# A state-space scan on one core: who makes the closing products of a batch, and who makes the masked copies of B

**Trace summary.** The page is one execution under the profiler, slowest core; times in us unless marked ns, Lnnn a source line. Parts: engine busy times, 40 slices in busy tenths (PEclk is TensorE's granted clock), DMA queues, the critical chain, the costliest instruction groups (busy, mean ns, idle before and its releaser), DMA issues.

```text
span 682.6 us, 12896 instructions
## 1 busy us (share of the span) xinstructions
PE 546.2 (80%) x3447; PEld 405.4 (59%) x3448; DVE 508.9 (75%) x1205; ACT 338.5 (50%) x809; POOL 455.8 (67%) x551
## 2 busy tenths in 40 slices
PE   3598987689899899989876789890376999999990
PEld 2433335457576667767554456580345779999990
DVE  7647678999999989999997652234766776666664
ACT  1755768656566746556722334320474654444430
POOL 3205693989999989998987687787125653555450
PEclk9999998999999999999998789986587989999995
DMA  7998000010000000000300433546961121222206
GB/s 239 188 299 255 0 6 0 1 62 1 1 1 0 0 0 0 0 0 0 124 0 12 120 87 126 163 131 205 336 222 36 49 62 49 55 55 61 54 25 184
DMA packets 55018, 54.84 MB, mean 80 GB/s; under 512 B 7743, under 2 KB 44182, under 8 KB 53952
## 3 DMA queue, kind: packets, MB, share of 16 engines
q1 hardware_dynamic: 49584, 42.57, 20.8%
q0 software_dynamic: 5392, 11.76, 6.5%
HBM read 34.24 MB, written 21.12 MB: 81 GB/s over the span
## 4 chain that ended last, share of the span: by engine, by line
PE 43%; DVE 26%; POOL 11%; issue 9%; ACT 6%; DMA 3%; DVEq 1%; SPq 0%; ACTq 0%; POOLq 0%
DVE arena L507 9%; PE bank L1401 6%; PE bank L1388 6%; POOL expert_rows L1910 6%; PE bank L1038 5%; PE bank L1040 4%; PE bank L1007 4%; POOL bd L1845 3%; DVE arena L470 2%; PE bank L1079 2%; PE bank L977 2%; PE bank L1243 1%; DVE bn L313 1%; DVE hbuf L684 1%; PE bank L1025 1%
## 5 line engine op out<-in xcount | busy, mean ns | idle before, releaser
L507 DVE TENSOR_TENSOR_SCAN arena<-bank,arena 128x256 f32<-128x256 f32 x256 | 160.9, 666 | 6.9 <-issue 5.1
L1857 POOL TENSOR_TENSOR arena<-arena 128x256 f32<-128x256 f32 x128 | 100.1, 785 | 28.8 <-DVE arena L470 23.7
L1535 ACT ACTIVATE arena<-delta,nega 128x256 f32<-128x256 f32 (+1 forms) x256 | 108.0, 499 | 8.8 <-DVE delta L428 7.0
L1038 PE MATMUL bank<-bd,xnw 128*128 128x258 f32 x256 | 85.0, 414 | 23.4 <-DVE arena L507 19.2
L1960 POOL DMA_INDIRECT pair_rows<-w1b,xnT x48 | 50.4, 1049 | 58.0 <-DVE w1b L766 50.1
L1007 PE MATMUL bank<-arena,ident 128*128 128x256 f32 x256 | 78.4, 390 | 9.9 <-POOL arena L1857 6.4
L470 DVE SCALAR_TENSOR_TENSOR arena<-arena,inva,bank 128x256 f32<-128x256 f32 x192 | 82.5, 455 | 0.1
L1836 POOL TENSOR_TENSOR bd<-cfs,btok 128x258 f32<-128x258 f32 x128 | 77.4, 625 | 0.0
L1040 PE MATMUL bank<-bd,xnw 128*128 128x256 f32 x256 | 77.2, 383 | 0.0
L1038 PEld LDWEIGHTS bank<-bd,xnw 128*128 128x128 f32 x256 | 43.1, 191 | 49.5 <-DVE arena L507 24.9
L1518 ACT ACTIVATE hbuf<-bank,inva 128x256 f32<-128x256 f32 x64 | 26.8, 470 | 76.3 <-PE bank L1025 76.1
(11 more groups left out here) (291 smaller groups left out, 1082.6 us busy)
## 6 DMA issues: line engine op xcount, KB each, us to landing
expert_rows<-bd SPq DMA_DIRECT2D x8, 1024.0 KB, 9.7
xnT<-expert_rows SPq DMA_DIRECT2D x4, 1024.0 KB, 4.9
bd<-in_w SPq DMA_DIRECT2D x4, 1024.0 KB, 13.2
arena<-in_w SPq DMA_DIRECT2D x4, 1024.0 KB, 14.2
slots_in<-bd POOLq DMA_DIRECT2D x1, 3120.0 KB, 23.1
xnT<-slots_in SPq DMA_DIRECT2D x48, 65.0 KB, 1.8
xnw<-expert_rows SPq DMA_DIRECT2D x3, 1024.0 KB, 6.3
bd<-in_w SPq DMA_DIRECT2D x8, 256.0 KB, 4.0
```

What stands on the lines that cost most here:

```text
L507: m = V.tensor_tensor_scan(zb[:, s % 8, r, :], dw_bank(par, s)[:, r * L:(r + 1) * L], abar[:, s % 8, r, :], 0.0, ALU.add, ALU.mult)
L1038: pe.matmul(o[:, :, 0:P + 1], xT[:, par, 0, h * P:(h + 1) * P], bd[:, par, 0, 2 * n2:2 * n2 + 2, :], start=True, stop=False, skip_group_ch ...
L1535: m = nc.scalar.activation(abar[:, s % 8, r, :], delta[:, h, bass.ds(b * L, L)], ACT.Exp, scale=negs[:, h, n:n + 1])
L1857: nc.gpsimd.tensor_tensor(zb[:, s % 8, 0, :], zb[:, s % 8, 0, :], zb[:, s % 8, 1, :], ALU.add).then_inc(S["q_ready"], 1)
```

**Timings so far.**

- median of 3 runs: 685.23 us (685.01 to 686.56)
- the profiled execution: 684.48 us, its span 682.6 us
- busy: PE, VectorE, ScalarE, GpSimd: 546.2, 508.9, 338.5, 455.8 us
- VectorE's scans L507, products L470: 160.9 and 82.5 us
- GpSimd's adds L1857, products L1854, bd L1836: 100.1, 50.1 and 77.4 us
- ScalarE's exponentials L1535, rows of C L1518: 108.0 and 26.8 us
- granted clock of PE in the scan: 1.00 from 138 to 330 us

**Computes.**

```
xn = layernorm(x)
x = x + state_space(xn) + expert_choice_moe(xn)       # layer 0
xn = layernorm(x)
x = x + retention(xn) + top2_moe(xn)                  # layer 1

# state_space, D = 256 channels, N = 16 states
X_main = silu(causal_conv4(layernorm(X) @ W_up1.T))
delta, B, C = softplus / split of X_main @ W_ll.T + b_ll
A = -exp(A_log)                                       # (256, 16)
A_bar = exp(delta * A);  U = X_main * (A_bar - 1) / A * B
H[t] = A_bar[t] * H[t-1] + U[t];   Y[t] = sum_n C[t, n] * H[t, :, n]
Y = Y * silu(Xn @ W_up2.T);  out = X + Y @ W_down.T + b_down
```

**Patch.** It has two parts, and some renaming of semaphores.

Closing products. VectorE's `finish` for batches 0 to 6 becomes `y_less`, the one difference that reads bank 5. The product M * x (`b_terms`) goes to GpSimd, after the add of its step 0, and the product with the gate (`gated_y`) to GpSimd after the add of step 4. For batch 7 `finish` stays on VectorE.

Masked copies of B. GpSimd's `pro_bd` makes token half 1 for batch 0 only. From batch 1 on ScalarE makes half 1 in `half_bd`, one state at a time, as a copy of 128 x 128 scaled by a column of `btok`: for n2 = 0, 1, 2 in steps 13, 14, 15 of the batch before, for n2 = 3 to 7 in steps 0, 1, 2, 4 and 6 of its own. PE waits for `half_ready` besides `bd_ready`. ScalarE's `pro_b`, `pro_b2` and `pro_b3` come at step 11 instead of 10.

```diff
@@ VectorE
+            def y_less(b, par):
+
+                dve.wait_ge(S["by_ready"], b + 1)
+                dve.wait_ge(S["p_free"], b * 16 + (16 + 8))
+                yf = yg[:, par, :, :].rearrange("p h l -> p (h l)")
+                V.tensor_tensor(yf, bank[5][:, :], yf, ALU.subtract).then_inc(S["y_free"], 1)
...
                     if s == 4 and later(b, 1):
-                        finish(b - 1, 1 - par)
+                        y_less(b - 1, 1 - par)
...
             with dve.Fori(0, 3) as i:
-                link.loop(i, 4)
                 main(i * 2 + 1, 1)
                 main(i * 2 + 2, 0)
-            link.end(3)
@@ PE
                     if h == 0:
                         pe.wait_ge(S["bd_ready"], b * 8 + n2 + 1)
+                        pe.wait_ge(S["half_ready"], b * 8 + n2 + 1)
@@ ScalarE
+            def half_bd(b, par, n2):
+
+                if n2 == 0:
+                    act.wait_ge(S["pro_bte"], b + 1)
+                    if not (isinstance(b, int) and b < 2):
+                        act.wait_ge(S["dw_ready"], b * 16 - 16)
+                for n in (2 * n2, 2 * n2 + 1):
+                    m = nc.scalar.activation(bd[:, par, 1, n, 0:P], bid[:, 0:P], ACT.Copy, scale=btok[:, par, 1, n:n + 1])
+                m.then_inc(S["half_ready"], 1)
...
                     if s == 1 and not (isinstance(b, int) and b == 0):
                         scaled_row(b - 1, 3)
+                    if later(b, 1) and s in (0, 1, 2, 4, 6):
+                        half_bd(b, par, (0, 1, 2, 4, 6).index(s) + 3)
...
-                        if s == 10:
+                        if s == 11:
                             pro_b(b + 1, 1 - par)
                             pro_b2(b + 1, 1 - par)
                             pro_b3(b + 1, 1 - par)
+                        if s > 12:
+                            half_bd(b + 1, 1 - par, s - 13)
@@ GpSimd
-                for c in range(2):
-                    m = nc.gpsimd.tensor_tensor(bd[:, par, c, n, :], bid[:, None, :].broadcast_to([P, 2, P + 1]),
-                                                btok[:, par, c, n, None].broadcast_to([P, 2, P + 1]), ALU.mult)
-                m.then_inc(S["bd_ready"], 1)
+                nc.gpsimd.tensor_tensor(bd[:, par, 0, n, :], bid[:, None, :].broadcast_to([P, 2, P + 1]),
+                                        btok[:, par, 0, n, None].broadcast_to([P, 2, P + 1]), ALU.mult).then_inc(S["bd_ready"], 1)
+                if not later(b, 1):
+                    nc.gpsimd.tensor_tensor(bd[:, par, 1, n, :], bid[:, None, :].broadcast_to([P, 2, P + 1]),
+                                            btok[:, par, 1, n, None].broadcast_to([P, 2, P + 1]), ALU.mult).then_inc(S["half_ready"], 1)
+
+            def b_terms(b, par):
+
+                pool.wait_ge(S["m_evac"], b + 1)
+                if later(b, 2):
+                    pool.wait_ge(S["dn_ready"], b + 1)
+                pool.sem_inc(S["pool_past"], 1)
+                nc.gpsimd.tensor_tensor(yg[:, par, :, :], xm[:, :, bass.ds(b * L, L)], mcur[:, par, :, :], ALU.mult
+                                        ).then_inc(S["by_ready"], 1)
+
+            def gated_y(b, par):
+
+                pool.wait_ge(S["y_free"], b + 2)
+                pool.sem_inc(S["pool_past"], 1)
+                nc.gpsimd.tensor_tensor(yg[:, par, :, :], yg[:, par, :, :], gate[:, :, bass.ds(b * L, L)], ALU.mult
+                                        ).then_inc(S["yg_ready"], 1)
...
+                    if s == 0 and later(b, 1):
+                        b_terms(b - 1, 1 - par)
+                    if s == 4 and later(b, 1):
+                        gated_y(b - 1, 1 - par)
```

More of the change, by code:

```diff
@@ L255, in layer_pair @@
                  "ee abs_r exp_r sm_exp ln_r cnt_in cnt_out "
-                 "ld_w1 ld_b ld_bp wsel_ready scattered rows_at4 rows_at5 rows_at6 rows_at7 xT_ps xT_sb up_lo up_hi hT_lo hT_hi w1_sb turned_ps turned_sb y_ps y_sb "
+                 "ld_w1 ld_b ld_bp  scattered rows_at4 rows_at5 rows_at6 rows_at7 xT_ps xT_sb up_lo up_hi hT_lo hT_hi w1_sb turned_ps turned_sb y_ps y_sb "
                  "y_row0 y_row1 y_row2 y_row3 pair_in0 pair_in1 pair_in2 pair_in3 all_sum sum_out "
-                 "kv_ps kv_sb vs_sb parity_ready kd_ready st_ps st_sb qk_ps qk_sb qd_sb s_ready pm_ready r_ps r_free vm_zero gc_ready gsq_ready gv_ready groot rstd_ready rstd_x rstd_t rstd_sb o_ready gate_ps gate_sb gated").split()
+                 "kv_ps kv_sb vs_sb tables_ready half_ready by_ready kd_ready st_ps st_sb qk_ps qk_sb qd_sb s_ready pm_ready r_ps r_free gc_ready gsq_ready gv_ready groot rstd_ready rstd_x rstd_t rstd_sb o_ready gate_ps gate_sb gated").split()
         S = {n: sem(n) for n in names}
@@ L1293, in selected @@
                 pe.wait_ge(S["dve_done"], 10)
-                pe.wait_ge(S["wsel_ready"], 1)
+                pe.wait_ge(S["kd_ready"], 2)
                 pe.wait_ge(S["turned_sb"], 1)
@@ L1661, in _ @@
             m.then_inc(S["act_link"], 1)
-            act.wait_ge(S["vm_zero"], 1)
+            act.wait_ge(S["tables_ready"], 2)
             for b in range(NB):
@@ L1694, in ret_out @@
                 nc.scalar.activation(retT[:, bass.ds(b * L, L)], bank[6 + par][:, 0:L], ACT.Copy).then_inc(S["r_free"], 1)
-            act.wait_ge(S["parity_ready"], 1)
+            act.wait_ge(S["tables_ready"], 1)
             qk_out(0, 0)
@@ L1799, in _ @@
             link(nc.gpsimd.tensor_tensor(parity[:, :], colv[:, C_HEAD:C_HEAD + 4], colv[:, C_HEAD + 4:C_HEAD + 8], ALU.add))
-            nc.gpsimd.tensor_tensor(parity[:, 0:2], parity[:, 0:2], parity[:, 2:4], ALU.add).then_inc(S["parity_ready"], 1)
+            nc.gpsimd.tensor_tensor(parity[:, 0:2], parity[:, 0:2], parity[:, 2:4], ALU.add).then_inc(S["tables_ready"], 1)
             pool.wait_ge(S["norm_ready"], 4)
@@ L1922, in _ @@
             pool.wait_ge(S["added1"], 64 * (E0 // 2))
-            nc.gpsimd.memset(vmf, 0.0).then_inc(S["vm_zero"], 1)
+            nc.gpsimd.memset(vmf, 0.0).then_inc(S["tables_ready"], 1)
             pool.wait_ge(S["ld_late"], 22 * 16)
@@ L1935, in _ @@
             link(nc.gpsimd.tensor_tensor(sc[:, :, :], sc[:, :, :], mkb[:, :, :], ALU.mult))
-            pool.sem_inc(S["wsel_ready"], 1)
+            pool.wait_ge(S["kd_ready"], 1)
+            pool.sem_inc(S["kd_ready"], 1)
             pool.wait_ge(S["dve_done"], 10)
```

**Estimate beforehand.** VectorE was taken to set the pace, GpSimd and PE close behind. Of 14.4 us removed, waits for PE left 9.0 over seven batches: 684.48 - 9.0 = 675.5 profiled, 676.2 as a median, range 671.5 to 682.0.

**Effect.** New time over old: 0.9894, so faster.

| | before | after |
|---|---|---|
| median, same chip | 685.89 us (685.01 to 687.65, 4 runs) | 679.89 us (677.32 to 680.44, 4 runs) |
| profiled execution, span | 684.48, 682.6 us | 677.32, 675.3 us |
| busy: PE, VectorE, ScalarE, GpSimd | 546.2, 508.9, 338.5, 455.8 us | 543.7, 497.4, 370.3, 436.5 us |

The ratio of after to before is 0.9894, with a 95% interval from 0.9873 to 0.9915: about 1.1% faster (the two medians alone give 0.9913, 6.0 us). 676.2 was forecast, with a range from 671.5 to 682.0. The median lies in that range, but not in the forecast's own 674.8 to 678.2: it lies where "partly given back" was put, 679 to 682. The two profiled executions differ by 7.2 us.

A forecast was written before the change was run, and what follows sets the result against it.

The forecast's parts named there:

- partly given back: Rival: VectorE's 1.39 falls behind finish, gated_y is late for down, or pairs cost 0.96; gain 3 to 6 us; chance 0.18.
- more: Rival: L482 doesn't wait for PE, since PE moves ahead with VectorE; up to 14.4 us goes, 670.8; chance 0.14.
- so scaled_row of step 5, and with it the chain to L985, stays on time ... Nothing.: ScalarE, steps 13 to 5: seven copy pairs, 4.6 us, fit in 6.1 of waits, leaving 1.5; no delay claimed.
- Batch 1: Term for VectorE's closing work there: next scan at 155.16 against 156.73, after PE's matmul; 1.57 us gained.
- btok's copy goes one step later, 0.8 us: On ScalarE: down, which waits for this copy, has more than 3 us, so the delay costs nothing.
- the 1.39: VectorE's unexplained wait ahead of finish in batches 2, 4, 6; no effect there, up to 4.2 us if behind finish.

The follow-up runs named there:

- products alone: Against the kernel before: GpSimd makes the two closing products and still all of bd, ScalarE makes no masked copies; 683.31 us, ratio 0.9967.
- down's evacuation first: Against the kernel after: ScalarE's step 2 evacuates down's result ahead of its pair of masked copies; 679.77 us, ratio to before 0.9903.
- transposes of B alone: Against the kernel after: PE's two transposes of the next batch's B stand behind step 5 instead of step 4; 675.15 us, ratio to before 0.9849.
- late pairs: Against the kernel after: ScalarE's pairs 3 to 7 move to steps 2, 3, 4, 6, 7, behind down's evacuation; 678.18 us, ratio to before 0.9883.
- both repairs: Against the kernel after: copy pairs 3 to 7 at steps 2, 3, 4, 6, 7 and B's transposes behind step 5; 672.23 us, ratio to before 0.9803.
- copies alone: Against the kernel after: VectorE keeps all of finish, ScalarE still makes the masked copies; 685.81 us, ratio to before 0.9990.

**Why the prediction was right, and where not.**

- **The mechanism held.** That VectorE is the bound and that L482 would then wait for PE, which had been hidden, gave 9.0 of a possible 14.4 us. The wait came in the six batches forecast, at 0.55 to 1.09 us, and not in the seventh. The run with the transposes of B moved shows that this wait is worth its full length: it adds up to 5.4 us between the first mark and the last, and six batches are 5.82 us shorter without it. So the rival "more" was real, but it needs that move; PE did not "move ahead with VectorE".
- **The step that failed** is "so scaled_row of step 5, and with it the chain to L985, stays on time ... Nothing." I added up ScalarE's idle time between two rows of C (6.1 us against 4.6 of pairs), and the sum was about right: 2.32 us of idle time was left at step 5 of batch 3, where I had 1.5. But that idle time is for PE, and PE's step 1 had become dependent on ScalarE in between: its transposes of x write the bank that L1541 empties, and L1541 stands behind the pairs of steps 0, 1 and 2. With VectorE 3.3 us ahead, PE reached it 0.84 us before ScalarE did. From there it went on to step 2's scan (0.48 us of stall) and to L491, whose wait is 1.09 us in these batches, where 0.65 was forecast. Cost 1.0 us in each of batches 3 and 5, 2.0 in all; the two runs that move L1541 ahead of one pair, or all late pairs behind it, give back 0.6 and 1.03 in each.
- **Batch 1 was mis-sized, 1.57 against 2.26, by another term that I had put at nothing:** "btok's copy goes one step later, 0.8 us". ScalarE's `pro_b2` goes with it, and GpSimd waits for that one in batch 0. Before, then after:

```profile
124.62 0.41 ACT L1497 ACTIVATE csp<-cres 16x256 bf16<-16x256 f32 x1
125.75 1.61 DVE L454 TENSOR_SCALAR w2b<-w1b 128x512 f32<-128x512 f32 x2
126.29 1.54 POOL L1836 TENSOR_TENSOR bd<-cfs,btok 128x258 f32<-128x258 f32 x2
```

```profile
125.34 0.42 ACT L1503 ACTIVATE csp<-cres 16x256 bf16<-16x256 f32 x1
125.68 0.96 DVE L454 TENSOR_SCALAR w2b<-w1b 128x512 f32<-128x512 f32 x2
127.13 0.60 POOL L1855 TENSOR_TENSOR bd<-cfs,btok 128x258 f32<-128x258 f32 x1
127.70 0.60 POOL L1858 TENSOR_TENSOR bd<-cfs,btok 128x258 f32<-128x258 f32 x1
```

  GpSimd makes both products of bd here in either kernel, since this is batch 0's own table. Before, they ran beside VectorE's L454; after, ScalarE's copy starts 0.72 us later, and they begin at 127.13, when L454 is over. In all nine profiles the two L454 take 1.61 us where `pro_b` stands at step 10 (before, the same with B's transposes moved, products alone) and 0.95 or 0.96 where it stands at step 11. VectorE was free for the closing work of batch 0 at 153.31 instead of 153.91, and PE's sum of step 15 started at 153.15 instead of 153.83. No run moved `pro_b` alone. That it made up for a third of what batches 3 and 5 lost is luck.
- **The end gave 0.7 back.** From the scan behind the closing work in batch 7 to the last L482 it is 27.81 us against 27.08. Of that 0.46 is the first of two small conversions (L502, 0.72 us instead of 0.25; the second takes 0.72 in every profile), which took so long in every run that had the products, the copies or both, and 0.25 in the two kernels without either; why, I can't say. The other 0.27 is in three profiles: from L491 to the last L482 it is 28.41 us after, 28.38 with down's evacuation first and 28.48 with the transposes of B alone, against 28.14 in both runs with the late pairs and 28.15 in the products alone. After, 0.18 of it is a stall of the scan at 347.58, which again starts 0.09 behind PE's difference; the other two have 0.13 and 0.25 at that scan. PE's granted clock was 0.50, the lower level of 1.2 GHz, from 340 to 345 us in the profile after, and a pair of L1012 took 1.19 us instead of 0.6; in the run with both repairs it was 1.00 there. That fits, but no run was made for it.
- **Prices.** A copy took 0.396 us (0.39 forecast) and a pair 0.58 or 0.59 from start to start (0.65 forecast). ScalarE: Activation LUTs, section "What ACT_TABLE_LOAD costs" of the Trainium skill gave 0.59 as an estimate, and the trace agrees. GpSimd's products took 1.27 us (1.3 forecast). The rule of GPSIMD Engine Reference, section "Performance versus the Vector engine" of the Trainium skill, that such work is about twice as slow there, agrees with 1.27 against 0.69, and its advice not to move it holds in this kernel only while GpSimd is full: the products alone left the six batches at 192.73 us against 192.80.
- **The sum.** 9.0 forecast; 9.0 - 2.0 (batches 3 and 5) + 0.7 (batch 1) - 0.7 (end) is 7.0, where the last L482 stands 6.9 sooner and the span is 7.3 less. So the number came near for a reason that is partly luck: two errors of 0.7 cancelled. The three causes that the rival "partly given back" names did not occur (the 1.39 is not behind L491, a pair costs 0.59, and in batch 3 `gated_y` ended at 220.12, 3.4 sooner than reckoned, just as far as VectorE was ahead), though it did name a delay in batches 3 and 5. The medians say 6.0; the profiled execution is the fastest of its four, and the other three have spans 2 to 3 us longer. What they lose, and where, is open, as no trace of them was taken.

What stays open: what a move of `pro1` would bring, since its 3 us in PE's queue are what step 2's scan waits for in every even batch (1.39 us, also in the fastest kernel), and why PE's granted clock differs between executions in batch 0.

**What to carry to other kernels.**

When work goes from the bound engine, look at what it had been hiding: here a 1 us wait of PE for ScalarE, worth nothing before and 5.8 us after. Adding up the idle time of the engine that takes the work isn't enough: put each added instruction in its queue and ask who waits for the instruction behind it, at the time at which that one will come once everything else is sooner. And when three engines are nearly full, a move may pay only with a second one that makes room for it: in six batches the products alone brought 0.07 us, the copies alone cost 0.72, and both together brought 5.38. Where a profile gives no reason for idle time, look up when the instruction that made the input ended: here that turned an unexplained stall into a wait for PE.

**What the runs showed of the hardware.**

VectorE and GpSimd slow each other by amounts that depend on the instruction. The two L454 (TENSOR_SCALAR, 128x512) took 1.61 us beside GpSimd's bd and 0.96 without it, and GpSimd's two products 1.54 beside them, against 0.60 for one without. In the copies alone, where GpSimd's small products had come to lie beside L484, L484 took 1.21 us (0.81 at this place before, 0.69 alone) and GpSimd's product of B and C (16x256) 1.22 instead of 0.72. On ScalarE a copy of 128 columns with a column as scale took 0.396 us, plain 0.298, and a pair of them 0.58 to 0.59 from start to start.
